# Closing down-projection matmul over 128 rows, and gate and up products as 1408 columns over three PSUM banks, in a one-core attention and FP4 feed-forward kernel

## The chip, the cores and the metric

The kernel runs on one core of a Trainium2 chip. The metric is the device time of one launch in microseconds (us), here the median of three runs of the kernel before: 2169.01 us. The trace and the profile page are those of one further, profiled execution.

## What is computed

One transformer layer in float32, for 8 batches of 2048 rows of 256 values: causal single-head attention with a residual and a layer norm, then a gated feed-forward block, again with a residual and a layer norm. The reference, cut to what matters:

```python
x = y_all
x = _layernorm(x + attention(x))             # softmax over the causal scores, Wo, bo
gate = fp4_linear(x, w_gate)                 # 256 -> 704
y    = fp4_linear(x, w_up)                   # 256 -> 704
h    = silu(gate) * y
x = _layernorm(x + fp4_linear(h, w_down))    # 704 -> 256
```

`fp4_linear` rounds both operands to a blockwise FP4 grid (16 values share a scale) and multiplies them in float32.

## The kernel before

The work is cut into tiles of 128 rows, 16 to a batch and 128 in all. It is one software pipeline: step t works on tile t's scores, on tile t-1's product of probabilities and values, on tile t-3's gate and up products and on tile t-5's down projection. Each engine has its own program with the same steps, written out by hand in order, and semaphores tie them; nothing is planned at run time. With i = t mod 16 the number of score columns grows, (i+1) times 128, and so do the lengths of the steps; at i = 0 a new batch begins.

A float32 product is made of three products of halves (`three`, lines 897 to 901: high by high, high by low, low by high), so each is three matmuls, with a weight load (PEld in the profile) ahead of each.

The order of TensorE (PE) in a step is: the value product V of tile t (lines 1087 to 1091, group psS<-wvo; it waits at line 1084 for `h_done` of the multiply of tile t-4), the transposes of x of tile t-3 (line 1097), the first transposes of the probabilities (line 1039), the scores (`scores`), a piece of the next chunk (`do_work`, lines 953 and 962), the probabilities by the values (`with_v`, psO<-v_hi), the transposes of h (`turn_h`, line 1067), gate and up (`half`, lines 1070 to 1075 and 1129 to 1134, psS<-wgu), and the down projection (lines 1143 to 1154, psO<-wd).

The down projection contracts 704 rows: five blocks of 128 and one of 64. For the block of 64 the high half of h is copied twice by DMA into one tile of 128 rows (`hT_x`, line 400), so that one matmul (line 1152) does two of the three products, the low half of the weights lying in the lower rows of `wd_hi`; the third (line 1153, the closing matmul) contracts 64 rows. It closes the last accumulation of the step, and V of the next step is the next instruction on PE.

PSUM has eight banks of 512 columns here. `psS` is four of them. The scores use all four; V uses bank 2, the transposes of x bank 3. Gate is put into 352 columns each of banks 0 and 1, up into 352 columns each of banks 2 and 3: four parts, each of two blocks of 128 rows by three matmuls, 24 matmuls in all. After gate (12 matmuls) `gate_done` lets ScalarE (ACT) run Silu (line 615), with a load of its table ahead of it; after up (12 more) `up_done` lets VectorE (DVE) multiply (line 869, `h_done`). What follows on DVE is the scale of h (lines 770, 874, 881), the scale of x (770, 885, 889) and then the next step's first work: v_lo (781), xT_lo (785), nz (791), pT_lo (760), the maxima of the scores (810) and the bias of the exponential (824). ACT makes the exponential (580), then copies, then Silu; gate waits for the exponential of the same step (line 1128) since both use psS. GpSimd (POOL) rounds h and x to the grid (lines 465 to 500).

Of the kernel before, what the change touches and what calls it, by code (L numbers as in the profile page):

```python
# [29 lines left out]
ALU = mybir.AluOpType  # L30
ACT = mybir.ActivationFunctionType
# [3 lines left out]
BATCH, SEQ, H, INNER = 8, 2048, 256, 704  # L35
KH = H // P
TILES = SEQ // P
CHUNK = 4
ROWS = CHUNK * P
CHUNKS = TILES // CHUNK  # L40
BLOCK = 16
HALF = INNER // 2
KD = -(-INNER // P)
ODD = INNER - (KD - 1) * P
# [15 lines left out]
def groups(i):  # L60

    return i // CHUNK + 1
# [15 lines left out]
def program(nc, y, Wq, bq, Wk, bk, Wv, bv, Wo, bo, wg, wu, wd, out):  # L78
    ctx = ExitStack()
    with ctx:  # L80
        def sb(name, shape, dt=F32):
            return ctx.enter_context(nc.sbuf_tensor(name, shape, dt))

        def sem(name):
            return ctx.enter_context(nc.semaphore(name))
# [4 lines left out]
        wgu_hi, wgu_lo = sb("wgu_hi", [P, KH, 2 * INNER], F32R), sb("wgu_lo", [P, KH, 2 * INNER], F32R)  # L90
        wd_hi, wd_lo = sb("wd_hi", [P, KD, H], F32R), sb("wd_lo", [P, KD, H], F32R)
# [18 lines left out]
        xT_hi, xT_lo = sb("xT_hi", [P, H], F32R), sb("xT_lo", [P, H], F32R)  # L110
        ffn = sb("ffn", [P, 4, INNER])
        gate, h, hv = (ffn[:, n, :] for n in range(3))
        hp = ffn[:, 3, :].bitcast(F32R)
        hq = sb("hq", [P, 2, KD * P])
        hT_hi, hT_lo = sb("hT_hi", [P, KD * P], F32R), sb("hT_lo", [P, KD * P], F32R)
# [19 lines left out]
        psS = ctx.enter_context(nc.psum_tensor("psS", [P, CHUNKS * ROWS], F32))  # L135
# [3 lines left out]
        psO = ctx.enter_context(nc.psum_tensor("psO", [P, ROWS], F32))  # L139
# [19 lines left out]
        gate_done = sem("gate_done")  # L159
        up_done = sem("up_done")  # L160
        turned_h = sem("turned_h")
        down_done = sem("down_done")
        exp_done = sem("exp_done")
# [6 lines left out]
        silu_done = sem("silu_done")  # L170
# [9 lines left out]
        h_done = sem("h_done")  # L180
# [53 lines left out]
        for k in range(KH):  # L234
            for c in range(-(-FFN_TILES // CHUNK)):
                lo, hi = c * CHUNK, min((c + 1) * CHUNK, FFN_TILES)
# [9 lines left out]
        def score_bank(c):  # L246
            return psS[:, c * ROWS:(c + 1) * ROWS]
# [1 line left out]

        value_bank, x_bank = score_bank(2), score_bank(3)  # L250

        def gate_bank(a):
            return score_bank(a)

        def up_bank(a):
            return score_bank(2 + a)

        def both_halves(which):

            return psS[:, :].rearrange("p (w a n) -> p w a n", a=2, w=2)[:, which, :, 0:HALF]  # L260

        def in_halves(row):
            return row.rearrange("p (a n) -> p a n", a=2)

        def h_bank(a):

# [21 lines left out]
        def after_tile(it, t, each=1, more=0):  # L288

            return it * (TILES * each) + (t * each + more)  # L290
# [14 lines left out]
        def wait(eng, semaphore, value):  # L305
            if not (isinstance(value, int) and value <= 0):
                eng.wait_ge(semaphore, value)
# [204 lines left out]
        def _(act):  # L512
# [19 lines left out]
            def step(it, t, end=None):  # L532
# [4 lines left out]
                n = groups(turns(t - 1)[1]) if has(1) else 0  # L537
# [73 lines left out]
                if has(3):  # L611

                    wait(act, gate_done, after_tile(it, t - 3, more=1))
                    wait(act, h_done, after_tile(it, t - 4, more=1))
                    act.activation(in_halves(gate), both_halves(0), ACT.Silu).then_inc(silu_done, 1)
                if has(1):

                    wait(act, ln1, after_tile(it, t - 1, 4, 4))
# [16 lines left out]
        def _(dve):  # L635
# [112 lines left out]
            def step(it, t, end=None):  # L748
# [4 lines left out]
                n = groups(turns(t - 1)[1]) if has(1) else 0  # L753
# [46 lines left out]
                if has(0):  # L800
# [5 lines left out]
                    else:  # L806
                        for c in range(groups(i)):
                            wait(dve, scores_done, after_group(it, t, c + 1))
                            lo, hi = c * ROWS, min((c + 1) * ROWS, (i + 1) * P)
# [54 lines left out]
                if has(3):  # L864

                    wait(dve, silu_done, after_tile(it, t - 3, more=1))
                    wait(dve, h_quant, after_tile(it, t - 4, 4, 1))
                    wait(dve, up_done, after_tile(it, t - 3, more=1))
                    dve.tensor_tensor(in_halves(h), in_halves(gate), both_halves(1), ALU.mult).then_inc(h_done, 1)  # L869
                    wait(dve, h_done, after_tile(it, t - 3, more=1))  # L870
                    block_max(h_scale, h, hamax[:, :])
                    wait(dve, h_scale, after_tile(it, t - 3, 3, 1))
                    wait(dve, h_quant, after_tile(it, t - 5, 4, 4))
                    dve.tensor_scalar(hscale[:, (t - 3) % 2, :], hamax[:, :], SIXTH * NUDGE, 1e-12 * NUDGE,
                                      ALU.mult, ALU.max).then_inc(h_scale, 1)
# [20 lines left out]
        def _(pe):  # L896
            def three(dst, a_hi, a_lo, b_hi, b_lo, first, last):

                pe.matmul(dst, a_hi, b_hi, start=first, stop=False)  # L899
                pe.matmul(dst, a_hi, b_lo, start=False, stop=False)  # L900
                return pe.matmul(dst, a_lo, b_hi, start=False, stop=last)  # L901
# [4 lines left out]
            for n, raw_w in enumerate((raw_q, raw_k, raw_v)):  # L906
                for k in range(KH):
                    for m in range(KH):

                        mm = pe.transpose(psS[:, n * ROWS + m * H + k * P:n * ROWS + m * H + (k + 1) * P],  # L910
                                          raw_w[:, k * H + m * P:k * H + (m + 1) * P], ident[:, :])
# [30 lines left out]
            for m in range(KH):  # L942
                mm = product(psS[:, 3 * ROWS + KH + 1 + m:3 * ROWS + KH + 2 + m], lambda k: block_of(raw_qT, k, m),
                             lambda k: raw_bk[:, k:k + 1])
# [36 lines left out]
            for n in range(GU_BANKS):  # L981
                k, c = divmod(n, GU_BANKS // KH)
                wait_bank(n)
                for j in range(c * CHUNK, min((c + 1) * CHUNK, FFN_TILES)):
                    mm = pe.transpose(setup_bank(n)[:, (j % CHUNK) * P:(j % CHUNK + 1) * P],
                                      raw_gu[:, j * H + k * P:j * H + (k + 1) * P], ident[:, :])
                mm.then_inc(prep_pe, 1)
            pe.wait_ge(prep, PREP_D)
            for n, (q, end) in enumerate(down_blocks, GU_BANKS):
                rows = P if end < KD else ODD  # L990
                wait_bank(n)
                for j in range(q, end):
                    for m in range(KH):
                        mm = pe.transpose(setup_bank(n)[0:rows, (j - q) * H + m * P:(j - q) * H + (m + 1) * P],
                                          raw_d[:, m * INNER + j * P:m * INNER + j * P + rows], ident[:, :])
                mm.then_inc(prep_pe, 1)

            def step(it, t, end=None):
                def has(lag):
                    return exists(t - lag, end)  # L1000
# [3 lines left out]
                n = groups(turns(tp)[1]) if has(1) else 0  # L1004
# [62 lines left out]
                        mm = pe.transpose(bank[:, lo:lo + P], row[:, j * P:(j + 1) * P], ident[:, :])  # L1067
                    mm.then_inc(turned_h, 1)

                def half(dst, col):  # L1070
                    for k in range(KH):
                        ks = slice(k * P, (k + 1) * P)
                        mm = three(dst[:, 0:HALF], xT_hi[:, ks], xT_lo[:, ks],
                                   wgu_hi[:, k, col:col + HALF], wgu_lo[:, k, col:col + HALF], k == 0, k == KH - 1)
                    return mm

                before = pT_lo_set, after_group(it, t - 1, 0)
# [3 lines left out]
                if has(0):  # L1081
# [5 lines left out]
                    for k in range(KH):  # L1087
                        cols = chunk_cols(t // CHUNK, t % CHUNK * P, t % CHUNK * P + P)
                        mm = three(value_bank[:, 0:V_COLS], yT_hi[:, k, cols], yT_lo[:, k, cols],
                                   wvo_hi[:, k, :], wvo_lo[:, k, :], k == 0, k == KH - 1)  # L1090
                    mm.then_inc(v_done, 1)
                if has(3):

                    wait(pe, x_quant, after_tile(it, t - 3, 4, 4))
                    wait(pe, h_done, after_tile(it, t - 4, more=1))
                    for k in range(KH):
                        mm = pe.transpose(x_bank[:, k * P:(k + 1) * P], xq[:, (t - 3) % 2, k * P:(k + 1) * P], ident[:, :])  # L1097
                    mm.then_inc(turned_x, 1)
# [25 lines left out]
                if has(3):  # L1124
                    wait(pe, xT_lo_set, after_tile(it, t - 3, more=1))
                    if has(0):

                        wait(pe, exp_done, after_tile(it, t, more=1))
                    half(gate_bank(0), 0)
                    half(gate_bank(1), HALF).then_inc(gate_done, 1)  # L1130
                    if has(0):
                        wait(pe, v_lo_set, after_tile(it, t, more=1))
                    half(up_bank(0), INNER)
                    half(up_bank(1), INNER + HALF).then_inc(up_done, 1)
                if has(5):

                    wait(pe, hT_lo_set, after_tile(it, t - 5, 2, 1))
                    if has(1):
                        wait(pe, ln1, after_tile(it, t - 1, 4, 2))
                    else:  # L1140

                        wait(pe, ln2, after_tile(it, t - 6, 3, 1))
                    for j in range(KD - 1):
                        js = slice(j * P, (j + 1) * P)
                        if j == ROWS // P:
                            wait(pe, hT_lo_set, after_tile(it, t - 5, 2, 2))
                        three(psO[:, 0:H], hT_hi[:, js], hT_lo[:, js], wd_hi[:, j, :], wd_lo[:, j, :], j == 0, False)
                    last = slice((KD - 1) * P, KD * P)
                    wait(pe, hT_moved, 32 * (t - 4))
                    if t == 5:  # L1150
                        wait(pe, wd_moved, 16)
                    pe.matmul(psO[:, 0:H], hT_x[:, :], wd_hi[:, KD - 1, :], start=False, stop=False)
                    mm = pe.matmul(psO[:, 0:H], hT_lo[0:ODD, last], wd_hi[0:ODD, KD - 1, :], start=False, stop=True)  # L1153
                    mm.then_inc(down_done, 1)


# [27 lines left out]
```

## Time and profile before

| what | value |
|---|---|
| median of three runs | 2169.01 us (2166.86 to 2170.35) |
| the profiled execution's own time | 2167.99 us |
| its span, first to last instruction | 2166.2 us |
| PE busy | 2087.4 us, 96% of the span |
| VectorE (DVE) busy | 1452.5 us, 67% |
| ScalarE (ACT) busy | 1362.6 us, 63% |
| GpSimd (POOL) busy | 1327.9 us, 61% |
| chain that ended last | PE 83%, DVE 8%, ACT 4%, issue 3%, POOL 2% |

A busy share counts an engine from an instruction's start to its end. Matmuls overlap, and their ends are modelled: a matmul of 256 columns is shown as lasting 0.28 us while the next starts 0.12 us after it. So what PE spends on a matmul is read from one start to the next, and not from the duration. In a row of the timeline the first number is the start in the span, the second the duration; a bracket at the end gives the idle time of the engine before it, and what ended that.

### The profile page before, as it was taken

To read this page: it belongs to the slowest core of one execution; us is meant where nothing else is said; L and a number is where in the kernel's file an instruction comes from. 1 tells how busy PE (TensorE), PEld (TensorE's weight loads), DVE (VectorE), ACT (ScalarE), POOL (GpSimd) and SP (SyncE) were. 2 spreads that over 40 slices of the span, in tenths; PEclk is the share of its full clock that TensorE was granted. 3 is DMA by queue.
4 is the path that set the end of the run, shared out by engine and by line. 5 is a ranking of instruction groups with operands and counts; after the bars stand their busy time and mean duration, and the time that the engine had idled before them with its cause. 6 is when DMAs were issued, how large, how long until landed. Compare 5 with 4: busy or idle time off the path is not lost.

```text
span 2166.2 us, 40102 instructions
## 1 busy us (share of the span) xinstructions
PE 2087.4 (96%) x14168; PEld 1939.2 (90%) x14168; DVE 1452.5 (67%) x3605; ACT 1362.6 (63%) x2757; POOL 1327.9 (61%) x1308
## 2 busy tenths in 40 slices
PE   4799999999999999999999999999999999999997
PEld 3699999999999999999989999999999999999986
DVE  7666667666677666766677665776667666776654
ACT  1466567665676657765576656766667665776553
POOL 3375558654686547765577654865468655676546
PEclk7899999999999999999999999999999999999998
DMA  2000000000000001000000000000000000000000
GB/s 79 11 20 17 14 25 26 22 22 12 23 28 22 22 8 27 24 25 19 21 26 25 12 22 22 26 25 22 12 22 25 26 22 8 26 25 22 12 12 24
DMA packets 59735, 47.80 MB, mean 22 GB/s; under 512 B 7633, under 2 KB 59282, under 8 KB 59538
## 3 DMA queue, kind: packets, MB, share of 16 engines
q1 hardware_dynamic: 59538, 45.25, 7.3%
q8 instruction: 114, 1.87, 0.4%
q14 instruction: 83, 0.68, 0.1%
HBM read 19.99 MB, written 16.78 MB: 17 GB/s over the span
## 4 chain that ended last, share of the span: by engine, by line
PE 83%; DVE 8%; ACT 4%; issue 3%; POOL 2%; DMA 0%; SPq 0%; ACTq 0%; POOLq 0%; DVEq 0%
PE psS L899 15%; PE psS L901 13%; PE psS L900 13%; PE psO L899 9%; PE psO L901 8%; PE psO L900 8%; PE psA L1039 3%; PE psA L1067 2%; PE psB L1039 2%; PE psO L1153 2%; PE psC L899 2%; PE psC L900 1%; PE psC L901 1%; PE psS L1097 1%; PE psB L1067 1%
## 5 line engine op out<-in xcount | busy, mean ns | idle before, releaser
L580 ACT ACTIVATE probs<-psS,exp_bias 128x128 f32<-128x128 f32 (+15 forms) x128 | 149.7, 1170 | 377.0 <-DVE exp_bias L824 377.0
L899 PE MATMUL psS<-wgu_hi,xT_hi 128*128 128x352 f32 x1024 | 341.8, 334 | 3.7 <-ACT probs L580 2.8
L899 PE MATMUL psO<-v_hi,pT_hi 128*128 128x256 f32 x1088 | 323.2, 297 | 16.2 <-DVE pT_lo L760 16.2
L900 PE MATMUL psS<-wgu_lo,xT_hi 128*128 128x352 f32 x1024 | 330.7, 323 | 0.0
L901 PE MATMUL psS<-wgu_hi,xT_lo 128*128 128x352 f32 x1024 | 330.4, 323 | 0.0
L493 POOL TENSOR_TENSOR xv<-xv,xp 128x256 f32<-128x256 f32 x128 | 94.3, 737 | 382.7 <-DVE xp L777 382.7
L487 POOL TENSOR_TENSOR ffn<-ffn 128x704 f32<-128x704 f32 x128 | 217.8, 1702 | 164.4 <-DVE ffn L777 164.4
L901 PE MATMUL psO<-v_hi,pT_lo 128*128 128x256 f32 x1088 | 307.4, 283 | 0.0
L900 PE MATMUL psO<-v_lo,pT_hi 128*128 128x256 f32 x1088 | 306.9, 282 | 0.0
L465 POOL TENSOR_TENSOR ffn<-ffn,hinv 128x704 f32<-128x704 f32 x128 | 177.7, 1388 | 165.4 <-DVE hinv L881 162.9
L869 DVE TENSOR_TENSOR ffn<-ffn,psS 128x704 f32<-128x704 f32 x128 | 113.6, 888 | 202.6 <-PE psS L901 182.0
L899 PE MATMUL psS<-yT_hi,qT_hi 128*128 128x512 f32 (+3 forms) x640 | 242.9, 380 | 0.0
L901 PE MATMUL psS<-yT_hi,qT_lo 128*128 128x512 f32 (+3 forms) x640 | 233.8, 365 | 0.0
L899 PEld LDWEIGHTS psO<-v_hi,pT_hi 128*128 128x128 f32 x1088 | 206.8, 190 | 28.7 <-DVE pT_lo L760 25.6
L900 PE MATMUL psS<-yT_lo,qT_hi 128*128 128x512 f32 (+3 forms) x640 | 232.5, 363 | 0.0
L489 POOL TENSOR_TENSOR ffn<-ffn 128x704 f32<-128x704 f32 x128 | 218.3, 1705 | 10.0
L900 PEld LDWEIGHTS psO<-v_lo,pT_hi 128*128 128x128 f32 x1088 | 207.5, 191 | 2.6
L760 DVE TENSOR_TENSOR pT_lo<-psA,pT_hi 128x512 fp32r<-128x512 f32 (+1 forms) x192 | 119.1, 620 | 134.0 <-ACT pT_hi L546 134.0
L901 PEld LDWEIGHTS psO<-v_hi,pT_lo 128*128 128x128 f32 x1088 | 207.2, 190 | 0.0
L810 DVE TENSOR_REDUCE chunk_max<-psS 128x1 f32<-128x512 f32 (+3 forms) x288 | 178.8, 621 | 41.8 <-PE psS L901 21.4
L899 PEld LDWEIGHTS psS<-wgu_hi,xT_hi 128*128 128x128 f32 x1024 | 193.2, 189 | 8.3 <-issue 7.8
L900 PEld LDWEIGHTS psS<-wgu_lo,xT_hi 128*128 128x128 f32 x1024 | 193.6, 189 | 0.0
(159 smaller groups left out, 6233.9 us busy)
## 6 DMA issues: line engine op xcount, KB each, us to landing
y_in<-in_L_attn_y_all SPq DMA_DIRECT2D x32, 512.0 KB, 4.4
out<-x SPq DMA_DIRECT2D x128, 128.0 KB, 1.9
hT_x<-hT_hi SPq DMA_DIRECT2D x256, 32.0 KB, 1.8
nx<-in_L_ffn_w_down SPq DMA_DIRECT2D x1, 704.0 KB, 6.9
ffn<-in_L_ffn_w_gate SPq DMA_DIRECT2D x1, 640.0 KB, 5.1
ffn<-in_L_ffn_w_up SPq DMA_DIRECT2D x1, 640.0 KB, 5.7
probs<-in_L_attn_Wq SPq DMA_DIRECT2D x1, 256.0 KB
probs<-in_L_attn_Wk SPq DMA_DIRECT2D x1, 256.0 KB
```

What stands on the lines that cost most here:

```text
L465: pool.tensor_tensor(blocks(out), blocks(src), spread(inv, n), ALU.mult).then_inc(done, 1)
L487: pool.tensor_tensor(hv, hv, hp.bitcast(F32), ALU.add).then_inc(h_quant, 1)
L489: pool.tensor_tensor(hp.bitcast(F32), hv, hp.bitcast(F32), ALU.subtract).then_inc(h_quant, 1)
L493: pool.tensor_tensor(xv[:, :], xv[:, :], xp[:, :].bitcast(F32), ALU.add).then_inc(x_quant, 1)
L580: act.activation(probs[:, t % 2, 0:(i + 1) * P], psS[:, 0:(i + 1) * P], ACT.Exp, bias=exp_bias[:, t % 2:t % 2 + 1], accum_out=row_sum[:, t ...
L760: dve.tensor_tensor(pT_lo[:, slot, 0:w], psAB(g)[:, 0:w], pT_hi[:, slot, 0:w].bitcast(F32), ALU.subtract).then_inc(pT_lo_set, 1)
L810: dve.tensor_reduce(chunk_max[:, c:c + 1], psS[:, lo:hi], AX.X, ALU.max).then_inc(max_part, 1)
L869: dve.tensor_tensor(in_halves(h), in_halves(gate), both_halves(1), ALU.mult).then_inc(h_done, 1)
L899: pe.matmul(dst, a_hi, b_hi, start=first, stop=False)
L900: pe.matmul(dst, a_hi, b_lo, start=False, stop=False)
L901: return pe.matmul(dst, a_lo, b_hi, start=False, stop=last)
L1039: mm = pe.transpose(psAB(g)[:, (j % CHUNK) * P:(j % CHUNK + 1) * P], probs[:, tp % 2, j * P:(j + 1) * P], ident[:, :])
```

## The change

Three things are edited. (1) The closing matmul takes all 128 rows of `hT_lo` and of `wd_hi`. Rows 64 to 127 of `hT_lo` in that block are zero, because the columns of `hq` from 704 on are set to zero once, so the sum is the same. (2) Gate and up become one run of 1408 columns in psS: bank 0 holds gate 0 to 511, bank 1 gate 512 to 703 and up 0 to 319, bank 2 up 320 to 703. That is 18 matmuls, six each of 512, 512 and 384 columns. `gate_done` comes after the first 12, `up_done` after the last 6. Silu and the multiply read flat rows of 704. (3) Bank 3 no longer holds up, and the transposes of x wait for an exponential of the step before in place of `h_done`.

```diff
+        def gate_up(lo, hi):
+            return psS[:, lo:hi]
...
-                    act.activation(in_halves(gate), both_halves(0), ACT.Silu).then_inc(silu_done, 1)
+                    act.activation(gate, gate_up(0, INNER), ACT.Silu).then_inc(silu_done, 1)
...
-                    dve.tensor_tensor(in_halves(h), in_halves(gate), both_halves(1), ALU.mult).then_inc(h_done, 1)
+                    dve.tensor_tensor(h, gate, gate_up(INNER, 2 * INNER), ALU.mult).then_inc(h_done, 1)
...
-                def half(dst, col):
+                def gate_up_bank(n):
+                    lo, hi = n * ROWS, min((n + 1) * ROWS, 2 * INNER)
                     for k in range(KH):
                         ks = slice(k * P, (k + 1) * P)
-                        mm = three(dst[:, 0:HALF], xT_hi[:, ks], xT_lo[:, ks],
-                                   wgu_hi[:, k, col:col + HALF], wgu_lo[:, k, col:col + HALF], k == 0, k == KH - 1)
+                        mm = three(gate_up(lo, hi), xT_hi[:, ks], xT_lo[:, ks],
+                                   wgu_hi[:, k, lo:hi], wgu_lo[:, k, lo:hi], k == 0, k == KH - 1)
                     return mm
...
                     wait(pe, x_quant, after_tile(it, t - 3, 4, 4))
-                    wait(pe, h_done, after_tile(it, t - 4, more=1))
+                    if has(-1):
+                        wait(pe, exp_done, after_tile(it, t - 1, more=1))
...
-                    half(gate_bank(0), 0)
-                    half(gate_bank(1), HALF).then_inc(gate_done, 1)
+                    gate_up_bank(0)
+                    gate_up_bank(1).then_inc(gate_done, 1)
                     if has(0):
                         wait(pe, v_lo_set, after_tile(it, t, more=1))
-                    half(up_bank(0), INNER)
-                    half(up_bank(1), INNER + HALF).then_inc(up_done, 1)
+                    gate_up_bank(2).then_inc(up_done, 1)
...
-                    mm = pe.matmul(psO[:, 0:H], hT_lo[0:ODD, last], wd_hi[0:ODD, KD - 1, :], start=False, stop=True)
+                    mm = pe.matmul(psO[:, 0:H], hT_lo[:, last], wd_hi[:, KD - 1, :], start=False, stop=True)
```

## Rows read from the trace of the kernel before

**Rows 1.** The page: busy time by engine.

```profile
PE 2087.4 (96%) x14168; PEld 1939.2 (90%) x14168; DVE 1452.5 (67%) x3605; ACT 1362.6 (63%) x2757; POOL 1327.9 (61%) x1308
```

**Rows 2.** Timeline, PE: the end of step 73 and the start of step 74.

```profile
1214.74 0.28 PE L1152 MATMUL psO<-wd_hi,hT_x 128*128 128x256 f32 x1
1214.95 0.38 PE L1153 MATMUL psO<-wd_hi,hT_lo 64*128 64x256 f32 x1
1215.26 0.39 PE L899 MATMUL psS<-wvo_hi,yT_hi 128*128 128x258 f32 x1
1215.49 0.29 PE L900 MATMUL psS<-wvo_lo,yT_hi 128*128 128x258 f32 x1
1215.61 0.29 PE L901 MATMUL psS<-wvo_hi,yT_lo 128*128 128x258 f32 x1
```

**Rows 3.** The instructions of line 1153: durations in ns, least/median/most.

```profile
L1153 PE MATMUL psO<-wd_hi,hT_lo x128: 380/382/579, 119.0 to 2159.9; 64*128 64x256 f32 x128
```

**Rows 4.** Timeline, PE: the end of step 127, which no V follows.

```profile
2109.57 0.38 PE L1153 MATMUL psO<-wd_hi,hT_lo 64*128 64x256 f32 x1
2109.88 0.44 PE L1097 MATMUL psS<-ident,late 128*128 128x128 f32 x2
```

**Rows 5.** Timeline, PE: second and last of the 24 gate and up matmuls, step 73.

```profile
1209.28 0.32 PE L900 MATMUL psS<-wgu_lo,xT_hi 128*128 128x352 f32 x1
...
1212.80 0.32 PE L901 MATMUL psS<-wgu_hi,xT_lo 128*128 128x352 f32 x1
```

**Rows 6.** Timeline, PE: scores of 512 and of 384 columns, projections of 512.

```profile
1201.36 0.39 PE L900 MATMUL psS<-yT_lo,qT_hi 128*128 128x512 f32 x1
...
1203.89 0.28 PE L899 MATMUL psS<-yT_hi,qT_hi 128*128 128x256 f32 x1
...
1105.54 0.33 PE L900 MATMUL psS<-yT_lo,qT_hi 128*128 128x384 f32 x1
...
1106.42 0.23 PE L1029 MATMUL psS<-mask,ident_bf 128*128 128x128 bf16 x1
...
1239.53 0.39 PE L900 MATMUL psC<-yT_lo,wqk_hi 128*128 128x512 f32 x1
...
1240.46 0.39 PE L901 MATMUL psC<-yT_hi,wqk_lo 128*128 128x512 f32 x1
```

**Rows 7.** Timeline, ACT and DVE: Silu and multiply of step 73, start of step 74.

```profile
1210.17 1.28 ACT L615 ACT_TABLE_LOAD   x1
1211.46 0.76 ACT L615 ACTIVATE ffn<-psS 128x704 f32<-128x704 f32 x1
...
1213.26 0.89 DVE L869 TENSOR_TENSOR ffn<-ffn,psS 128x704 f32<-128x704 f32 x1 [2.06 <-PE psS L901]
...
1216.29 0.26 ACT L565 ACTIVATE row_shift<-psS,shift_b 128x1 f32<-128x1 f32 x1 [1.98 <-PE psS L901]
```

**Rows 8.** Chain of waits, start and length: where it leaves PE and returns.

```profile
1086.47 0.27 ACT hT_hi L551
...
1104.87 0.44 PE psS L1097 x2
```

**Rows 9.** Busy time by engine from V of step 65 to V of step 66.

```profile
1092.75:1103.54 10.79, 10.09 (x72) 9.33 (x71) 9.33 (x25) 9.23 (x21) 9.67 (x10) 1.00 0.06 19
```

**Rows 10.** Timeline, DVE: entry into steps 68, 69 and 73.

```profile
1129.51 0.25 DVE L889 RECIPROCAL xinv<-xsize 128x16 f32<-128x16 f32 x1
...
1129.78 0.42 DVE L781 TENSOR_TENSOR v_lo<-psS,v_hi 128x256 fp32r<-128x256 f32 x1
...
1142.35 0.42 DVE L781 TENSOR_TENSOR v_lo<-psS,v_hi 128x256 fp32r<-128x256 f32 x1 [0.32 <-ACT v_hi L567]
...
1200.80 0.42 DVE L781 TENSOR_TENSOR v_lo<-psS,v_hi 128x256 fp32r<-128x256 f32 x1 [0.58 <-ACT v_hi L567]
```

**Rows 11.** Timeline, ACT and PE: end of the exponential and start of gate, step 68.

```profile
1134.19 0.19 ACT L580 ACTIVATION_READ_ACCUMULATOR probs<-psS,exp_bias 128x1 f32 x1
...
1134.53 0.40 PE L899 MATMUL psS<-wgu_hi,xT_hi 128*128 128x352 f32 x1
```

More of the change, by code:

```diff
@@ L250, in program @@
         value_bank, x_bank = score_bank(2), score_bank(3)
[L252 to L263, printed above, removed]
+        def gate_up(lo, hi):
+            return psS[:, lo:hi]
         def h_bank(a):
```

## The prediction, written before the changed kernel ran

> **What bounds the kernel now.** I read the page first: PE is busy for 96% of the span, the next engine for 67% [rows 1]. Since a matmul's shown duration overlaps its successor, that share proves little, so I went to the timeline of PE alone and measured from start to start. A run of equal matmuls keeps a fixed pace: 22 intervals of the 352-column form take 3.52 us, 0.160 us each [rows 5], and the two 258-column matmuls at the end of rows 2 are 0.12 us apart. The reader is to see that in a long step PE issues at this pace from end to end, so whatever PE no longer does there, the step no longer lasts. The one place that breaks the pace is the end of each step: from line 1152 to the closing matmul 0.21 us, from there to V 0.31 us, from V's first to its second matmul 0.23 us, where 0.12 us each is the pace [rows 2]. The chain of waits then shows where PE is not the bound: in the batch that starts at step 64 it leaves PE at 1086.47 us for ACT, DVE and POOL and comes back at the x transposes of step 66, at 1104.87 us [rows 8]. The entries of DVE into steps 68, 69 and 73 tell how long that lasts [rows 10].
>
> **The closing matmul.** What it costs above the pace is 0.09 + 0.19 + 0.11 = 0.39 us [rows 2]. It is the same each time: 382 ns is the median duration and 380 ns the least of 128 [rows 3]. And it goes with the 64-row form and not with what comes after, as the end of step 127 shows, where no V follows: again 0.31 us pass before the next matmul [rows 4]. With 128 rows it has the shape of line 1152, so I take the pace on both sides: 0.39 us saved on each of 128 tiles, 49.9 us in all if PE bounds everywhere. Its longer weight load is covered, as are those of all other 256-column matmuls at 0.12 us. Its operands ask for no new wait: the low half of h is awaited whole, and the copied rows of wd_hi are awaited once. From below, the saving is bounded by nothing (a gap that stays), from above by 0.39 us, as no interval can go under the pace.
>
> **Gate and up.** 24 matmuls at 0.160 us make 3.84 us a tile. For the new widths the trace has the scores: 2.53 us for 11 intervals of 512 columns, 0.230 us, and 0.88 us for five of 384, 0.176 us [rows 6]. 12 x 0.230 + 6 x 0.176 = 3.82 us, 0.024 us less a tile. The projections, the other 512-column form, run at 0.93 / 4 = 0.2325 us [rows 6] and would make it 0.006 us more; I take the scores, which write the same banks. The bounds over 128 tiles are -3.1 and +0.8 us. Six weight loads a tile go too; they are hidden now and bring nothing.
>
> The Trainium skill (TensorE: Matmul & The Clock Gate, section Back-to-back issue gap) gives a lone matmul columns / 2.4 GHz + 2.5 ns. By that, an estimate, the 24 would take 3.58 us and the 18 3.57 us, a gain of 0.015 us a tile in place of 0.024; the measured 0.160 us against its 0.149 us speaks for the rows, which I use.
>
> **What moves on ACT and DVE.** `gate_done` now stands behind 12 matmuls of 0.230 us in place of 0.160, 0.84 us later. In step 73 Silu starts at 1211.46 us, so it moves to 1212.30 and ends at 1213.06; the multiply, which waits for up, started at 1213.26 and would now at about 1213.24 [rows 7]. So Silu stays ahead by some 0.2 us, and costs nothing; without that cover each 0.1 us of delay would go to the multiply. Behind Silu on ACT stand the shift of x (line 619), the variance, the table load of the next exponential, and then row_shift of the next step, which idles 1.98 us for V [rows 7]; 0.84 us later and V 0.41 us earlier leave 0.7 us. Behind the multiply on DVE stands everything up to v_lo, which idles 0.58 us in step 73 [rows 10]; with V earlier by 0.39 us against up, 0.19 us is left. The multiply's consumer on PE is V, through `h_done`: the multiply ends at 1214.15 us and V starts at 1215.26 [rows 2, 7], and 0.39 us less still leaves it behind. Flat reads in place of two halves I cost at nothing: the same 704 elements. The new wait of the x transposes is for an exponential that the gate products of the step before awaited already, and the old one was awaited by V; in the last steps without V nothing waits there [rows 4]. No DMA and no work of SP or POOL is moved.
>
> **What of it reaches the end.** A tile's gain is 0.39 + 0.024 = 0.414 us. There are 128 closings, in steps 5 to 132. Those after step 126 fall into the draining pipeline and are left out: 122. At a batch's start other engines bound the time. The chain's stretch from 1086.47 to 1104.87 us [rows 8] has a fixed length and holds the closings of steps 64 and 65; PE is busy for 10.09 of 10.79 us there [rows 9]. After that DVE goes straight from one step into the next: in step 68 its last reciprocal ends at 1129.76 us and v_lo starts at 1129.78 [rows 10], so an earlier V finds DVE busy, and the exponential, which ends at 1134.38 us with gate starting at 1134.53 where PE had been free [rows 11], does not come earlier. So the closings of steps 66 and 67 are lost too. In step 69 DVE idles 0.32 us for V [rows 10], which nearly takes in the next gain, and by step 73 the 0.58 us takes in all. I count 4.1 closings lost in each of seven batch changes, 28.7. That leaves 93.3 x 0.414 = **38.6 us**. Against the profiled execution's own 2167.99 us this gives 2129.4 us; that execution lies 1.0 us below the median of 2169.01, so on the median the forecast is 2130 us.
>
> **The rivals.** *PE takes over sooner* (0.10). If only the two closings inside the chain's stretch are lost, 108 x 0.414 = 44.7 us, 2124 us; if none, 122 x 0.414 = 50.5 us, 2118.5 us. For it speaks the chain itself, which is on PE from step 66 on; against it rows 10 and 11.
>
> *The other engines hold on longer* (0.18). The 0.19 us that is left to DVE in long steps is thin: if hand-overs grow by that much, or if DVE needs until step 72 to get ahead, eight closings in 16 are lost: 122 - 56 = 66, 27 us, 2142 us. For it: DVE, ACT and POOL each are busy more than 9.2 of 10.79 us in a short step [rows 9]. Against it: the idle time of 0.32 us already in step 69 [rows 10].
>
> *The change does not do what it says* (0.05): the gap belongs to the hand-over from one accumulation to the next, or to the DMA-fed operand, and the 128-row form has it too. Then gate and up decide, -3 to +1 us, 2166 to 2170 us. Against it stands the end of step 127 [rows 4], where the next work is a transpose and the gap is the same.
>
> The Trainium skill (TensorEngine Tiling (Array Packing), Overview and Performance Considerations) speaks of a contraction of up to 64 rows as a case for row tiling, with up to twice the throughput. By that rule the 64-row form should cost no more than the full one, the gap would be the hand-over's, and the time this rival's; rows 2 and 4 bear it out badly, since nothing runs beside that form here.
>
> *Silu takes the place of up* (0.03), the case that ends slower. Silu's table load, 1.28 us, runs ahead of `gate_done` now [rows 7]. If it ended up behind it, Silu would end at 1214.3 us and the multiply would start 1.1 us late. In the four to five steps per batch in which DVE is the bound, seven times over, that is 31 x 1.1 = 34 us; in long steps V would wait for the multiply at 1215.2 us, which gives back the whole 0.39 us: 2169 + 34 = 2203 us. It decides from a delay of Silu of 1.04 us on (the 0.84 and the 0.2 that are left). Against it: the table load follows the copies of h at once and waits for no matmul.
>
> **How the numbers follow.** The forecast, four closings lost, has 0.64 and spans 2125 to 2137 us (33 to 45 us, the bounds of gate and up in it). With most of the first two rivals the range is 2118 to 2142 us. 0.2%, some 4.3 us, is about what a measurement of this kernel tells from no change: faster than that are the forecast and the first two rivals, 0.92; the gap that stays is the same, 0.05; Silu gives slower, 0.03.
>
> **What would show it.** In the profile after: line 1153 at about 280 ns, with 0.12 us to V; V's first matmul at V's pace; gate and up 12 x 0.230 and 6 x 0.176 us; Silu starting 0.7 to 0.84 us later than now after the first gate matmul in long steps, with the multiply still released by PE; DVE's idle time ahead of v_lo near 0.2 us in long steps and gone in steps 67 to 69, where gate waits longer for the exponential. I am wrong if the 0.31 us stays, if the multiply is released by Silu in long steps, or if row_shift stops waiting for V.

## The result, and the profile after

The changed kernel takes 2133.12 us (median of four runs, 2131.36 to 2133.47); the kernel before, with the runs made beside it, 2169.68 us. The ratio is 0.9832, 95% interval 0.9815 to 0.9849: 36.6 us less. The forecast was 2130 us in a range of 2118 to 2142. The profiled execution took 2132.89 us with a span of 2131.1 us, 35.1 us less than the span before. The kernel before was run again with each group of experiments, with medians from 2166.61 to 2169.68 us, so kernels of different groups are compared by their ratios to it. One run of all was slow, 3388.29 us at a granted clock of 0.556, and is left out of the median of its kernel, the one with two closing matmuls.

From the page of the changed kernel, the busy times and the code fetches of TensorE (q8: packets, MB, share of 16 engines):

```profile
PE 2042.5 (96%) x13400; PEld 1852.1 (87%) x13400; DVE 1453.2 (68%) x3605; ACT 1366.2 (64%) x2757; POOL 1332.4 (63%) x1308
q8 instruction: 108, 1.77, 0.4%
```

PE is still busy for 96%: as before, that share tells nothing of what was gained [rows 1]. The timeline of PE does, at the end of step 73 of the changed kernel (start, duration; lines 890 to 892 are 899 to 901 of before, 1144 and 1145 are 1152 and 1153):

```profile
1195.11 0.28 PE L1144 MATMUL psO<-wd_hi,hT_x 128*128 128x256 f32 x1
1195.23 0.28 PE L1145 MATMUL psO<-wd_hi,hT_lo 128*128 128x256 f32 x1
1195.35 0.28 PE L890 MATMUL psS<-wvo_hi,yT_hi 128*128 128x258 f32 x1
1195.47 0.28 PE L891 MATMUL psS<-wvo_lo,yT_hi 128*128 128x258 f32 x1
1195.59 0.28 PE L892 MATMUL psS<-wvo_hi,yT_lo 128*128 128x258 f32 x1
```

All four intervals are 0.12 us. The three of 0.21, 0.31 and 0.23 us are gone [rows 2], 0.39 us as forecast. Gate and up of the same step, the second, the 13th (the first of 384 columns) and what follows the last:

```profile
1189.71 0.39 PE L891 MATMUL psS<-wgu_lo,xT_hi 128*128 128x512 f32 x1
...
1192.26 0.35 PE L890 MATMUL psS<-wgu_hi,xT_hi 128*128 128x384 f32 x1
...
1193.33 0.28 PE L890 MATMUL psO<-wd_hi,hT_hi 128*128 128x256 f32 x1
```

11 intervals of 512 columns take 2.55 us, 0.232 us each, and six of 384 columns 1.07 us, 0.178 us each. 12 x 0.232 + 6 x 0.178 = 3.85 us, against 3.84 us for the 24 of before [rows 5]. The 0.024 us a tile did not come. ACT and DVE around it:

```profile
1190.55 1.28 ACT L606 ACT_TABLE_LOAD   x1
1192.46 0.76 ACT L606 ACTIVATE ffn<-psS 128x704 f32<-128x704 f32 x1 [0.63 <-PE psS L892]
...
1193.63 0.89 DVE L860 TENSOR_TENSOR ffn<-ffn,psS 128x704 f32<-128x704 f32 x1 [2.06 <-PE psS L892]
...
1196.27 0.26 ACT L556 ACTIVATE row_shift<-psS,shift_b 128x1 f32<-128x1 f32 x1 [0.96 <-PE psS L892]
...
1196.84 0.42 DVE L772 TENSOR_TENSOR v_lo<-psS,v_hi 128x256 fp32r<-128x256 f32 x1 [0.20 <-ACT v_hi L558]
```

Silu now waits 0.63 us for gate, where before it followed its table load at once [rows 7]. The multiply is still released by PE, after the same 2.06 us of idle time; row_shift's wait for V has gone from 1.98 to 0.96 us, and v_lo's from 0.58 to the 0.20 us that was forecast as 0.19 [rows 7, 10].

Where the gain arrives is read from the steps. Here are the stretches from V of one step to V of the next, for steps 64 to 69 of the changed kernel (us, then busy time of PE, PEld, DVE, ACT and POOL, then clock and DMA):

```profile
1057.77:1074.65 16.88, 16.70 (x126) 15.56 (x125) 10.24 (x28) 10.07 (x22) 8.87 (x8) 1.00 0.06 19
1074.65:1085.44 10.79, 10.01 (x66) 8.58 (x64) 9.50 (x25) 9.43 (x21) 9.55 (x10) 1.00 0.06 19
1085.44:1097.67 12.23, 11.57 (x71) 10.09 (x72) 9.29 (x25) 9.18 (x21) 10.89 (x11) 1.00 0.06 17
1097.67:1109.93 12.26, 12.22 (x76) 10.48 (x75) 9.08 (x25) 9.70 (x21) 10.22 (x11) 1.00 0.22 59
1109.93:1122.51 12.58, 12.31 (x84) 11.11 (x83) 9.86 (x27) 9.90 (x21) 10.98 (x13) 1.00 0.06 17
1122.51:1135.32 12.81, 12.81 (x88) 11.68 (x87) 9.99 (x28) 10.10 (x22) 10.46 (x11) 1.00 0.06 17
```

and of the kernel before, without that of step 65 [rows 9]:

```profile
1075.50:1092.75 17.25, 17.07 (x131) 16.22 (x131) 10.27 (x27) 10.35 (x22) 8.99 (x9) 1.00 0.05 14
...
1103.54:1115.74 12.20, 11.84 (x77) 10.64 (x76) 9.28 (x25) 9.33 (x21) 10.74 (x12) 1.00 0.06 17
1115.74:1128.19 12.45, 12.44 (x81) 11.16 (x81) 9.22 (x25) 9.61 (x21) 10.22 (x11) 1.00 0.25 59
1128.19:1140.75 12.56, 12.49 (x89) 11.76 (x89) 9.83 (x27) 9.74 (x21) 11.13 (x12) 1.00 0.05 17
1140.75:1153.73 12.98, 12.98 (x93) 12.26 (x92) 9.85 (x28) 9.86 (x22) 10.25 (x11) 1.00 0.05 16
```

Six closings, each 0.39 us cheaper, should take 2.34 us off these six steps. They take off 0.37, 0, -0.03, 0.19, -0.02 and 0.17 us, 0.68 us in all: 1.66 us, or 4.3 closings, are lost. The chain of the changed kernel shows the same stretch off PE as before [rows 8]:

```profile
1068.65 0.27 ACT hT_hi L542
...
1087.07 0.44 PE psS L1090 x2
```

18.42 us, against 18.40. So the closings of steps 64 and 65, which lie in it, bring nothing there: V of step 65 does come 0.37 us sooner after V of step 64, but the transposes of x in step 66 then stand idle for POOL 0.64 us where it was 0.34:

```profile
1087.07 0.44 PE L1090 MATMUL psS<-ident,late 128*128 128x128 f32 x2 [0.64 <-POOL late L491]
```

And the chain leaves PE a second time, from the transposes of h in step 67 to gate of step 68, where the chain of before stays on PE:

```profile
1103.78 0.27 ACT hT_hi L542
...
1106.54 1.28 ACT L606
...
1116.57 0.47 PE psS L890
```

These 12.79 us go through ACT, with the load of Silu's table (1.28 us) in them, and then through DVE from the multiply to the bias of the exponential. The closing of step 67 lies in them, and gate of step 68 finds PE idle for 0.25 us, waiting for the exponential, where it was 0.07 before.

### The profile page after: what moved, and what is told of

Same layout as the page of the kernel before. It is cut to its first block, busy times and chain, and to the rows that moved or that the text cites. A ratio compares the mean times of both kernels' runs of the same rounds, so it can differ in the third digit from the quotient of the medians.

```text
span 2131.1 us, 38563 instructions
## 1 busy us (share of the span) xinstructions
PE 2042.5 (96%) x13400; PEld 1852.1 (87%) x13400; DVE 1453.2 (68%) x3605; ACT 1366.2 (64%) x2757; POOL 1332.4 (63%) x1308
## 4 chain that ended last, share of the span: by engine, by line
PE 78%; DVE 9%; ACT 6%; issue 3%; POOL 2%; DMA 1%; SPq 0%; ACTq 0%; POOLq 0%; DVEq 0%
PE psS L890 13%; PE psS L892 13%; PE psS L891 13%; PE psO L890 8%; PE psO L891 8%; PE psO L892 8%; PE psA L1030 3%; PE psA L1058 2%; PE psB L1030 2%; PE psC L890 2%; PE psC L891 1%; PE psC L892 1%; PE psS L1090 1%; DVE pT_lo L751 1%; ACT probs L571 1%
## 5 line engine op out<-in xcount | busy, mean ns | idle before, releaser
L890 PE MATMUL psS<-wgu_hi,xT_hi 128*128 128x512 f32 (+1 forms) x768 | 300.0, 391 | 5.0 <-ACT probs L571 4.2
L891 PE MATMUL psS<-wgu_lo,xT_hi 128*128 128x512 f32 (+1 forms) x768 | 289.0, 376 | 0.0
L892 PE MATMUL psS<-wgu_hi,xT_lo 128*128 128x512 f32 (+1 forms) x768 | 288.6, 376 | 0.0
L462 POOL TENSOR_TENSOR hq<-ffn,hscale 128x704 f32<-128x704 f32 x128 | 178.2, 1392 | 18.5 <-POOL ffn L480 0.4
L890 PE MATMUL psO<-wd_hi,hT_hi 128*128 128x256 f32 x640 | 182.4, 285 | 5.2 <-DVE hT_lo L757 5.0
```

The source lines that it names most:

```text
L462: pool.tensor_tensor(blocks(hq[:, tile % 2, 0:INNER]), blocks(hp.bitcast(F32)), spread(hscale[:, tile % 2, :], INNER // BLOCK), ALU.mult). ...
```

## The experiments

**One edit at a time.** The kernel before with the closing matmul of 128 rows alone:

```diff
-mm = pe.matmul(psO[:, 0:H], hT_lo[0:ODD, last], wd_hi[0:ODD, KD - 1, :], start=False, stop=True)
+mm = pe.matmul(psO[:, 0:H], hT_lo[:, last], wd_hi[:, KD - 1, :], start=False, stop=True)
```

> The kernel before with the closing matmul of 128 rows alone, gate and up left as 24 matmuls of 352 columns. If the whole gain comes from the closing matmul: 2131 to 2136 us, as the changed kernel (2133.1), with 0.12 us on both sides of the closing matmul. If the wider gate and up products carry the part that was forecast for them (0.024 us a tile, some 2 us): 2135 us. If the gain needs both edits: above 2145 us.

2128.84 us; ratio to the kernel before 0.9822 (0.9808 to 0.9835). The closing matmul carries the whole gain, and a little more than the whole: this kernel's median is 4.3 us under the changed kernel's, 2.2 us by the ratios, whose intervals overlap. The complement, the changed kernel with that line put back:

> The changed kernel with the closing matmul put back to 64 rows. If gate and up bring nothing by themselves: 2167 to 2172 us, as the kernel before (2169.7), and the 0.21, 0.31 and 0.23 us at the end of each step are back. If they bring their forecast part: 2167 us. If the later Silu costs something once the closing matmul is long again: above 2172 us.

2170.05 us, ratio 1.0012 (1.0004 to 1.0021), 2.9 us above the kernel before in the same comparison. Gate and up in three banks bring nothing; here they cost, slightly.

**What they cost, and where.** The matmul on the copied tile waits for its DMA in the changed kernel. PE in step 52:

```profile
867.77 0.28 PE L892 MATMUL psO<-wd_hi,hT_lo 128*128 128x256 f32 x1
868.40 0.39 PE L1144 MATMUL psO<-wd_hi,hT_x 128*128 128x256 f32 x1 [0.34 <-DMA hT_x<-hT_hi]
```

0.63 us in place of 0.12. Measured from start to start over the whole timeline there are five such places of more than 0.15 us, 2.5 us in all, in steps 20, 52, 84, 101 and 116. The kernel before has one of 0.32 us in step 100, the one with the closing matmul alone none; the one with gate and up alone has four, 2.2 us, in steps 20, 52, 84 and 116. What three banks change around that copy is TensorE's program: 12 instructions a tile fewer, 108 fetches of code and not 114. So the fetches fall elsewhere in the steps. In step 52 the two copies are issued from 864.61 us on, and one fetch starts between 866.0 and 867.6 us, before the second copy has landed (issues of SyncE, and the DMA of that stretch):

```profile
864.61 1.11 SPq L391 DMA_DIRECT2D hT_x<-hT_hi  x2
...
q8 instruction: 1, 0.02, 4.0%
```

All 128 pairs of copies in the changed kernel's trace, set beside the fetches, show the same. 103 pairs have no fetch starting between their issue and their landing, and land within 2.49 us. 25 have one; 22 of them take over 3 us, and the five that stall PE are among these, with 3.39 to 4.08 us. In the thirteen kernels of this document no pair without a fetch takes more than 2.75 us. I gave the program its length back with waits that are long fulfilled:

```diff
                         ks = slice(k * P, (k + 1) * P)
+                        pe.wait_ge(w_lo_set, len(w_banks))
+                        pe.wait_ge(consts_set, 12)
+                        pe.wait_ge(w_loaded, 16 * 8)
                         mm = three(gate_up(lo, hi), xT_hi[:, ks], xT_lo[:, ks],
```

> The changed kernel, with three waits that are long fulfilled ahead of each group of three gate and up matmuls, so that TensorE's program gets back the length it has with 24 matmuls (114 fetches of code in place of 108). The changed kernel lost 2.5 us in five stalls of the matmul on the copied tile, in steps 20, 52, 84, 101 and 116, and with the closing matmul alone there is none. If those stalls come from where the fetches of code fall beside the copies: the stalls move or go, and the time is 2128 to 2131 us without them, ratio 0.982. If three banks by themselves make the copies late: five stalls again and 2133 us.

2131.67 us, ratio 0.9838 (0.9823 to 0.9853). It has 112 fetches, not the 114 that I wanted, and two stalls, in steps 85 and 101, 1.1 us together. The kernel with two closing matmuls, further below, has three banks too, and 109 fetches: two stalls, in steps 68 and 101, 1.1 us. Idle time of line 1144 in the changed kernel (PE and its weight load added):

```profile
  DMA hT_x<-hT_hi: 4.5, 9
```

and of the same matmul in the padded one:

```profile
  DMA hT_x<-hT_hi: 1.9, 4
```

The stalls moved with the length of the program, while the banks stayed, and a copy lands late only where a fetch falls beside it. By what route a fetch delays a copy is not shown, and no run placed one beside the other on purpose. The change of the median, 1.5 us, is no more than these kernels' runs differ among themselves.

**Is it the 64 rows or the end of the accumulation?** The changed kernel with the 64-row matmul back, but one place earlier:

```diff
+pe.matmul(psO[:, 0:H], hT_lo[0:ODD, last], wd_hi[0:ODD, KD - 1, :], start=False, stop=False)
 wait(pe, hT_moved, 32 * (t - 4))
...
-pe.matmul(psO[:, 0:H], hT_x[:, :], wd_hi[:, KD - 1, :], start=False, stop=False)
-mm = pe.matmul(psO[:, 0:H], hT_lo[:, last], wd_hi[:, KD - 1, :], start=False, stop=True)
+mm = pe.matmul(psO[:, 0:H], hT_x[:, :], wd_hi[:, KD - 1, :], start=False, stop=True)
```

> The changed kernel, with the 64-row matmul back but one place earlier, ahead of the matmul on the copied tile, so that it no longer stands at the end of the accumulation. If the 64-row form costs 0.39 us wherever it stands: 2166 to 2172 us, the excess now in the interval before it, after it and at the next matmul, inside the down projection. If the cost belonged to the hand-over from one accumulation to the next: 2131 to 2136 us, as with 128 rows.

2168.87 us, ratio 1.0007 (0.9998 to 1.0016): the whole gain is gone again. PE at the end of step 73 of that kernel:

```profile
1214.45 0.28 PE L892 MATMUL psO<-wd_hi,hT_lo 128*128 128x256 f32 x1
1214.66 0.38 PE L1141 MATMUL psO<-wd_hi,hT_lo 64*128 64x256 f32 x1
1214.97 0.39 PE L1145 MATMUL psO<-wd_hi,hT_x 128*128 128x256 f32 x1
1215.20 0.28 PE L890 MATMUL psS<-wvo_hi,yT_hi 128*128 128x258 f32 x1
1215.32 0.28 PE L891 MATMUL psS<-wvo_lo,yT_hi 128*128 128x258 f32 x1
```

The 0.21, 0.31 and 0.23 us have moved with the 64-row matmul, into the middle of the accumulation, and the hand-over to V, now behind a 128-row matmul, costs 0.12 us. So the hand-over is not the cause. The weight load ahead of this matmul has 64 rows as well; no run parted the two, so the 0.39 us belong to the pair.

**Per matmul or per change of form?** The closing matmul as two of 64 rows and 128 columns:

```diff
-mm = pe.matmul(psO[:, 0:H], hT_lo[:, last], wd_hi[:, KD - 1, :], start=False, stop=True)
+pe.matmul(psO[:, 0:P], hT_lo[0:ODD, last], wd_hi[0:ODD, KD - 1, 0:P], start=False, stop=False)
+mm = pe.matmul(psO[:, P:H], hT_lo[0:ODD, last], wd_hi[0:ODD, KD - 1, P:H], start=False, stop=True)
```

> The changed kernel, with the closing matmul as two matmuls of 64 rows and 128 columns each, one behind the other. If the cost is that of going into the 64-row form and out of it again: 0.39 us as with one, plus 0.1 us for one more matmul, so 2174 to 2184 us. If each matmul of 64 rows costs 0.39 us: some 36 us more than with one, 2200 to 2210 us.

2174.62 us, ratio 1.0032 (1.0022 to 1.0041). PE at the end of a step:

```profile
1217.22 0.28 PE L1144 MATMUL psO<-wd_hi,hT_x 128*128 128x256 f32 x1
1217.43 0.33 PE L1145 MATMUL psO<-wd_hi,hT_lo 64*128 64x128 f32 x1
1217.59 0.27 PE L1146 MATMUL psO<-wd_hi,hT_lo 64*128 64x128 f32 x1
1217.79 0.39 PE L890 MATMUL psS<-wvo_hi,yT_hi 128*128 128x258 f32 x1
1218.01 0.28 PE L891 MATMUL psS<-wvo_lo,yT_hi 128*128 128x258 f32 x1
```

From line 1144 to V's second matmul 0.79 us with two, 0.75 us with one [rows 2]. A second matmul of 64 rows adds 0.04 us and not 0.39: the price is paid once for going into the form and out of it.

**Are closings at a batch change lost?** The 64-row form put back in 32 of the 128 closings, once in short steps (28 at batch changes and four behind the last V, where the pipeline drains) and once in long ones:

```diff
+rows = ODD if 0 <= t % TILES < 4 else P      # the other kernel: 8 <= t % TILES < 12
-mm = pe.matmul(psO[:, 0:H], hT_lo[:, last], wd_hi[:, KD - 1, :], start=False, stop=True)
+mm = pe.matmul(psO[:, 0:H], hT_lo[0:rows, last], wd_hi[0:rows, KD - 1, :], start=False, stop=True)
```

> The changed kernel, with the 64-row closing matmul put back in the steps with t mod 16 from 0 to 3 alone, 32 closings of 123 to 0.39 us each. If the gain of these closings is lost at a batch change, because ACT, DVE and POOL set the time there: at most 3 us above the changed kernel in the same call of comparisons, so a ratio to the kernel before within 0.15% of the changed kernel's 0.983. If every closing counts: 12 us more, ratio 0.989.

> The same with t mod 16 from 8 to 11, also 32 closings, in steps where PE goes at its pace from end to end. If PE sets the time there: 0.39 x 32 = 12.5 us above the changed kernel, ratio 0.989, some 10 us more than with the early steps. If the closings count the same wherever they are: the same time as with the early steps.

Early: 2133.05 us, ratio 0.9844 (0.9830 to 0.9859), which is the changed kernel's time. Late: 2144.67 us, ratio 0.9897 (0.9882 to 0.9912), 11.6 us more, 0.36 us for each of the 32. As many matmuls of 64 rows cost 11.6 us where PE goes at its pace, and nothing at a batch change or in the drain. In the trace of the early kernel the stretches of steps 64 and 67 are 0.44 us longer together than in the changed kernel, and those of steps 68 and 69 are 0.48 us shorter: a closing there can come sooner, and a later wait takes it back.

**What sets the time there?** First ACT's two table loads, taken away in the steps with t mod 16 from 0 to 4 of every batch but the first (gate goes without its Silu in the tiles of these steps):

```diff
-act.activation(gate, gate_up(0, INNER), ACT.Silu).then_inc(silu_done, 1)
+fn = ACT.Copy if t >= TILES and t % TILES < 5 else ACT.Silu
+act.activation(gate, gate_up(0, INNER), fn).then_inc(silu_done, 1)
...
-if has(3) and has(-1):
+if has(3) and has(-1) and not (t >= TILES and t % TILES < 5):
```

> The changed kernel, with Silu replaced by a copy in the steps with t mod 16 from 0 to 4 of every batch but the first (35 steps), and the load of the exponential's table after it left out; so two table loads of 1.28 us less on ACT in each, and gate without its Silu there. If the chain through ACT sets the time at a batch change: the 0.2 to 0.8 us for which PE stands still there in each of these steps, as it waits for the exponential, for the low half of h and for x, shrink by more than half, 10 to 25 us less than the changed kernel. If POOL, with about 10 us of work a step, sets it: less than 5 us less.

2130.34 us, ratio 0.9831 (0.9815 to 0.9848). The median is 2.8 us below the changed kernel's, the ratio is the same within 0.2 us, with 2.56 us less of ACT in each of 35 steps: ACT's loads are little of it. They are not nothing. In the trace of this kernel the chain stays on PE from step 67 to gate of step 68, that gate stands idle for 0.10 us and not 0.25, and the stretches of steps 65 and 68 are 0.16 and 0.14 us shorter. Then POOL, in the same steps and, as a control, in long ones:

```diff
+cut = BLOCK if t >= TILES and t % TILES < 5 else INNER      # the control: 7 <= t % TILES < 12
-pool.tensor_tensor(hp.bitcast(F32), hv, hp.bitcast(F32), ALU.subtract).then_inc(h_quant, 1)
+pool.tensor_tensor(hp[:, 0:cut].bitcast(F32), hv[:, 0:cut], hp[:, 0:cut].bitcast(F32), ALU.subtract).then_inc(h_quant, 1)
```

> The changed kernel, with POOL's subtraction for the rounding of h done on 16 of 704 columns in the steps with t mod 16 from 0 to 4 of every batch but the first, so some 1.5 us of POOL less in each of 35 steps; h is not rounded right there. Taking ACT's table loads away in these steps gave only 2.8 us. If POOL's chain sets the time at a batch change: 8 to 30 us less than the changed kernel (2133), and PE's waits for x ahead of line 1091 in steps 65 to 68 shrink. If DVE sets it: less than 4 us.

> The same with t mod 16 from 7 to 11, the control: there PE goes at its pace, so the same saving of POOL's work brings nothing, within 3 us of the changed kernel.

2120.85 us, ratio 0.9786 (0.9769 to 0.9802); the control 2131.85 us, ratio 0.9837 (0.9823 to 0.9852), so 11.0 us less than the control. By the two profiles some 1.0 us of that lies behind the last V, where the condition holds too. Steps 65 to 68 of the kernel with less work on POOL:

```profile
1070.18:1080.77 10.59, 9.88 (x67) 8.65 (x65) 8.96 (x25) 9.22 (x21) 8.78 (x11) 1.00 0.06 19
1080.77:1092.03 11.26, 11.26 (x73) 9.97 (x71) 8.67 (x25) 9.24 (x21) 8.68 (x10) 1.00 0.06 19
1092.03:1104.28 12.25, 12.22 (x77) 10.48 (x76) 9.06 (x25) 9.69 (x21) 8.74 (x11) 1.00 0.21 58
1104.28:1116.84 12.56, 12.29 (x84) 11.10 (x83) 9.85 (x27) 9.91 (x21) 9.46 (x13) 1.00 0.06 18
```

Step 66 has lost 0.97 us and PE is busy through all of it, step 65 has lost 0.20 us; steps 67 and 68 have not moved. So POOL's work on h sets step 66 and 0.20 us of step 65, and it does not set 67 and 68. There, in both kernels, the transposes of x start 0.90 us after V, just behind POOL, and not 0.72 us as in long steps; but POOL itself had stood idle for DVE's part of x (line 768), 0.36 and 0.80 us in the changed kernel, 1.69 and 2.28 us in this one. In step 68 the second stretch of the chain comes on top, the same 12.8 us in this kernel. What holds DVE's part of x was not followed further.

**A version that beats both.** In step 66 PE waits for x at line 1090, as shown above, and behind that wait stand scores that need no x. So, with gate and up as before and the closing matmul of 128 rows, I moved the transposes of x behind the scores where those leave bank 3 free, and ACT's and DVE's copies of x behind the work that the scores need (`turn_x` holds the two transposes):

```diff
...
+late_x = has(0) and groups(i) < 4
+if not late_x:
+    turn_x()
 turn_p(0, last_a)
 turn_p(1, last_b)
 if has(0):
     scores()
+if late_x:
+    turn_x()
```

> The closing matmul of 128 rows with gate and up as before (2128.8 us), and the transposes of x, with their copies on ACT and DVE, moved behind the scores in all steps with fewer than four groups of scores (t mod 16 below 12). If PE's waits for x in steps 65 to 68 (0.2 to 0.8 us each) are what is lost at a batch change: 4 to 10 us less, 2119 to 2125 us. If POOL's own cycle sets the time, the wait comes back at gate or at the next x: 2126 to 2131 us. If the later low half of x delays gate in long steps: above 2135 us.

2119.05 us, ratio 0.9778 (0.9763 to 0.9792): by the ratios 9.5 us less than with the closing matmul alone, 11.7 us less than the changed kernel. Some 2.6 us of it come once, in step 3, where the pipeline fills: PE idles 3.27 us for its first x there, and 5.06 with the closing matmul alone. The rest comes mostly from the batch changes. Its steps 64, 66 and 68:

```profile
1049.89:1066.42 16.53, 16.53 (x133) 16.10 (x131) 10.23 (x28) 10.19 (x22) 8.89 (x8) 1.00 0.06 20
...
1077.05:1088.94 11.89, 11.38 (x78) 10.53 (x77) 9.80 (x25) 9.45 (x21) 10.36 (x11) 1.00 0.06 18
...
1101.01:1113.82 12.81, 12.10 (x90) 11.64 (x89) 9.91 (x27) 9.80 (x21) 11.30 (x13) 1.00 0.06 19
```

0.34 us less than the changed kernel in step 66, and 0.35 us less in step 64, which I had not looked for: PE's idle time of 0.18 us for pT_lo there is gone, and pT_lo no longer stands behind xT_lo on DVE. That would explain it, but was not tried by itself. Step 68 has 0.23 us more.

## Why the prediction was right

**The closing matmul** was right in its size, 0.39 us, and in its cause. One step of the argument, that the gap goes with the form and not with what follows, rested on a single place [rows 4]; the kernel with the 64-row matmul one place earlier shows it. The rival of the hand-over falls with it. The Trainium skill says (TensorEngine Tiling (Array Packing), Key Properties) that a change of tiling mode, not merely of tile, drains the array; the runs are in line with that, with 0.39 us for going in and out and 0.04 us more where two matmuls lie between, if 64 rows count as another mode, which the trace does not say.

**Gate and up** were forecast at 0.024 us less a tile, -3.1 to +0.8 us. That term failed: their pace is that of the projections, 0.232 us, which I had as the other bound, and not that of the scores. 93.3 x 0.024 = 2.2 us of the forecast did not come. That scores and gate write the same banks was no reason to take the scores.

**What moves on ACT and DVE** was right in kind: Silu stays ahead of the multiply, v_lo's wait is 0.20 us where 0.19 was forecast. Silu's delay was mis-sized. Before, Silu had waited for its table load and not for gate [rows 7], so gate's delay of 0.84 us was not Silu's: counted from the first gate matmul Silu moved by 0.64 us, it ends 0.41 us ahead of the multiply where 0.2 was forecast, and row_shift waits 0.96 us where 0.7 was. "No DMA and no work of SP or POOL is moved" was where something was missed. None is moved within the steps; but a program with 12 instructions a tile fewer is fetched at other times, and the copy of h held PE up in five steps, 2.5 us in all. I had not looked at the slack of that copy.

**The closings lost** were counted as 4.1 in each batch change; the six steps above give 4.3, and 3.8 in the kernel with the closing matmul alone, where they take off 0.86 us. The kernels with the 64-row form in early or late steps show that they are lost, and where; so *PE takes over sooner* falls. The reason was partly wrong. I had DVE as the engine that binds from step 66 on, since it goes from one step into the next without a pause. In step 66 it is POOL's work on h, as the run with less of it shows. In step 68 the argument from DVE holds as far as the chain tells: gate waits for the exponential, and DVE's run from the multiply on is on that chain, but so is ACT's table load ahead of it, without which the wait is 0.10 us and not 0.25. No run made DVE's own work shorter there. *The other engines hold on longer* was wrong in long steps: there each of the 32 closings gave 0.36 us, though DVE had 0.20 us left.

Together: 38.6 us forecast and 36.6 measured. The profile adds up to it: 35.1 us of span and 2.2 us of stalls beyond the 0.3 us of before make 37.3, which is some 96 closings of 0.39 us, where 93.3 were counted. That this ends within 2 us of the forecast is partly luck: 2.2 us for gate and up did not come, 2.2 us of stalls were not forecast, and 0.9 us came from closings that had been counted as lost.

## What to carry to other kernels

Where PE issues at a steady pace, read it from start to start and look for the places that break the pace: one matmul of another row form cost 0.39 us on top of its own 0.12 us here, and filling it up with zero rows to the form of its neighbours cost nothing. A gain per step counts only in the steps that the engine sets: put the old form back in some steps, early and late, and the chip tells which they are. And where an engine stands at a wait with work behind it that needs nothing from that wait, try the order: here it was worth more than the widths of the matmuls.

## What was not expected

A change in the length of TensorE's program moved where a DMA of another queue came late: 108 fetches and five stalls in the changed kernel, 112 and two in the padded one, 114 and one or none in the kernel before and in the one with the closing matmul alone (two, 0.3 and 0.15 us, in the version with x moved). The Trainium skill (Runtime: NRT & Kernel Launch, Instruction fetch mechanics) has code refilled in blocks of 16 KiB, 256 instructions; 768 matmuls and as many weight loads fewer are six such blocks, which the 114 and 108 fetches of the two profiles agree with.

One DVE instruction takes four to five times as long in nine of 128 steps. Durations of line 768 on x (least/median/most, ns) in the changed kernel:

```profile
L768 DVE TENSOR_SCALAR xp<-xp x128: 260/283/1417, 79.2 to 2095.5; 128x256 fp32r<-128x256 f32 x128
```

and two rows of the timeline of step 65, POOL and DVE:

```profile
1083.05 1.39 POOL L462 TENSOR_TENSOR hq<-ffn,hscale 128x704 f32<-128x704 f32 x1
...
1083.18 1.42 DVE L768 TENSOR_SCALAR xp<-xp 128x256 fp32r<-128x256 f32 x1
```

DVE's starts just after POOL's instruction and ends 0.16 us after it; so do all nine, within 0.01 us, each starting while an instruction of POOL runs. In the kernel with less work on POOL, where that instruction is over sooner, seven of the nine, one in each later batch, are back at 0.28 us:

```profile
L769 DVE TENSOR_SCALAR xp<-xp x128: 260/282/1065, 78.9 to 2085.6; 128x256 fp32r<-128x256 f32 x128
```

In step 65 it lies on the chain into step 66, but POOL, whose next work is on this x, waits only 0.23 us for it. The multiply behind it on DVE waits too, and V of step 66 for the multiply: it starts 0.35 us after the closing matmul and not 0.12. With less work on POOL that wait is gone, which fits the 0.20 us that step 65 lost there. The Trainium skill (SBUF — State Buffer, Who interferes with whom) has DVE's `tensor_scalar` share a pair of ports with GpSimd in its two-port modes, and the later of the two blocked outright; these rows agree with that, though which mode the instruction ran in the trace does not say.
